# Layer norm of the next superchunk: from between the attention chunks to behind the feed-forward stage, and its transposes behind the output projection

## The chip, the cores and the metric

The kernel runs as one program on the eight cores of one Trainium2 chip. Each core computes one batch element of 8192 tokens by 1024 features, and the cores exchange nothing. The metric is the device time of the slowest core, in microseconds; the median of several executions counts.

## The reference

One transformer-like layer on a normalized input. Per batch element:

```python
xn  = layernorm(x)                                  # mean and variance over 1024 features
q, k, v = xn@wq.T+bq, xn@wk.T+bk, xn@wv.T+bv        # 16 heads of 64
intra = softmax(q k.T / 8) @ v                      # inside each chunk of 128 tokens
inter = softmax(causal(q kmean.T / 8)) @ vmean      # over the means of the chunks so far
attn  = (intra + inter) @ wo.T + bo
ffn   = (gelu(xn@U1@V1 + b1) @ U2) @ V2 + b2        # rank 256, width 4096
out   = x + attn + ffn
```

## The kernel before

A core keeps all weights in SBUF as bf16. The main loop runs over 16 superchunks (`sc`) of 512 tokens, each of four chunks (`cc`, or tiles `st`) of 128 tokens. Each engine works strictly in the order in which the program lists its instructions; each wait is on a counter (`c_t` for TensorE, `c_v` for VectorE, `c_s` for ScalarE). A superchunk goes through these stages:

1. QKV projections (L435, L454), from `xn_fm`, the normalized tokens with features on partitions. ScalarE evicts q and k (L444), VectorE evicts v (L468) into `v_tm`. The first matmul waits for `xn_ready`, the last copy into `xn_fm`.
2. Sums of the next superchunk's tokens (`emit_ln_sums`, L337), means of k and v per chunk.
3. Attention. `emit_p1(cc)` makes scores (L545, L573), exponentiates them on ScalarE (L556, L592) and sums them on VectorE (L560, L597), which ends in `neglse`. `emit_lse_bounce(cc)` transposes `neglse` (L626), and sends it through DRAM and back as rows on GpSimd's DMA queue (L641, L644, L656). `emit_p2_av(cc)` makes the transposed scores with these rows added (L683, L693, L701, L714), exponentiates (L725, L731) and multiplies by v (L757, L781). VectorE copies the result to `attn_fm` (L793). In the order of TensorE, `emit_p1(cc + 2)` follows the product with v of chunk `cc`. The first product with U1 (L813) stands between chunk 0's and chunk 1's first scores.
4. Feed-forward: 32 groups, each of two matmuls with V1 (L853), a Gelu on ScalarE (L861) and two matmuls with U2 (L877), accumulated in banks 6 and 7. VectorE copies the sum into `Q_fm` (L895).
5. Output projection (L909, L919, L926) with the copies of the last step as input: eight groups of 11 matmuls. Its first matmul waits for all that VectorE has done up to the `Q_fm` copies. VectorE adds the residual from `x_buf` (L933) and SyncE stores (L944).

The layer norm of the next superchunk stands between these stages. `emit_ln_tile` normalizes one tile of 128 tokens: ScalarE takes a Square with an accumulated sum (L354), a Ln (L358) and an Exp (L362), and VectorE one scaled copy (L366). The normalized tile is written into `xn_tm`, which is the memory of `v_tm`; so tile `cc` may be written only when chunk `cc`'s product with v is done, and that is its guard, `av_done_prev`. `emit_xnt` then transposes the four tiles on TensorE (L391, 32 small matmuls) in eight groups, and VectorE copies each group into `xn_fm` (L400). Before the change, tile `cc` is emitted behind the product with v of chunk `cc`, and `emit_xnt` between the last U2 matmul and the `Q_fm` copies. Before the first superchunk, the same two functions run alone.

The last superchunk has no successor, so it runs without any of this.

Of the kernel before, what the change touches and what calls it, by code (L numbers as in the profile page):

```python
# [71 lines left out]
def build_nc(nsc=NSC_FULL, debug=False):  # L72
# [98 lines left out]
    c_t = Ctr(nc, "c_t")  # L171
# [144 lines left out]
    kq_guard = (c_t, 0)  # L316
# [4 lines left out]
    av_done_prev = [0]  # L321
# [23 lines left out]
    def emit_ln_tile(scx, st, avg):  # L345
        parx = scx % 2
        xbx = x_buf[:, parx * 4096:(parx + 1) * 4096]
        xt = xbx[:, st * 1024:(st + 1) * 1024]
        xnt = xn_tm[:, st * 1024:(st + 1) * 1024]
        s_sq = stats[:, st * 4 + 1:st * 4 + 2]  # L350
        s_nm = stats[:, st * 4 + 2:st * 4 + 3]
        s_rs = stats[:, st * 4 + 3:st * 4 + 4]
        pm.do("s", (lambda xt=xt, xnt=xnt, s_sq=s_sq, s_nm=s_nm: lambda e:
                    e.activation(xnt, xt, AF.Square, bias=s_nm,  # L354
                                 accum_out=s_sq))(),
              waits=[ln_sums_g[0], avg, c_s.snap()], incs=[(c_s, 1)])
        pm.do("s", (lambda s_sq=s_sq, s_rs=s_rs: lambda e:
                    e.activation(s_rs, s_sq, AF.Ln, bias=cvals[:, 0:1],  # L358
                                 scale=cvals[:, 6:7]))(),
              waits=[c_s], incs=[(c_s, 1)])  # L360
        pm.do("s", (lambda s_rs=s_rs: lambda e:
                    e.activation(s_rs, s_rs, AF.Exp, scale=cvals[:, 1:2]))(),  # L362
              waits=[c_s], incs=[(c_s, 1)])
        sw2 = [c_s.snap()]
        pm.do("v", (lambda xt=xt, xnt=xnt, s_nm=s_nm, s_rs=s_rs: lambda e:
                    e.tensor_scalar(xnt, xt, s_nm, s_rs, ALU.add,  # L366
                                    ALU.mult))(),
              waits=sw2 + [c_v.snap()], incs=[(c_v, 1)])
        return c_v.n
# [8 lines left out]
    def pool_next():  # L378
        bk = pool_i[0]
        pool_i[0] = (bk + 1) % 6  # L380
        return bk

    def emit_xnt(ln_done_x):
        for st in range(4):
            for half in range(2):
                bk = pool_next()
                w = [(c_v, ln_done_x[st]), bank_free[bk]]
                for eci in range(4):
                    ec = half * 4 + eci
                    pm.do("t", (lambda bk=bk, st=st, ec=ec, eci=eci: lambda e:  # L390
                                e.matmul(B[bk][:, eci * 128:(eci + 1) * 128],  # L391
                                         xn_tm[:, st * 1024 + ec * 128:
                                               st * 1024 + ec * 128 + 128],
                                         ident_b[:], start=(eci == 0),
                                         stop=(eci == 3)))(),
                          waits=(w if eci == 0 else ()),
                          incs=([(c_t, 1)] if eci == 3 else ()))
                bank_gen[bk] = c_t.n
                pm.do("v", (lambda bk=bk, st=st, half=half: lambda e:
                            e.tensor_copy(  # L400
                                xn_fm[:, 0:4096].rearrange(
                                    "p (ec f) -> p ec f", ec=8)[
                                    :, half * 4:half * 4 + 4,
                                    st * 128:st * 128 + 128],
                                B[bk][:].rearrange("p (a b) -> p a b", a=4)))(),
                      waits=[(c_t, bank_gen[bk]), xnfm_guard], incs=[(c_v, 1)])
                bank_free[bk] = (c_v, c_v.n)
        return c_v.n

    ln_sums_g[0] = (c_v, emit_ln_sums(0))  # L410
    ln_next = [emit_ln_tile(0, st, (c_t, 0)) for st in range(4)]
    xn_ready_next = emit_xnt(ln_next)

    for sc in range(nsc):
# [412 lines left out]
        for cc in range(4):  # L827
            if cc + 1 < 4:
                nl = emit_p1(cc + 1)
            vm_ready = vm_ready_cc[cc]  # L830
            exp_done_st[0] = {}
            emit_p2_av(cc, flat_v[cc], 0)
            if cc + 1 < 4:
                flat_v[cc + 1] = emit_lse_bounce(cc + 1, nl)
            emit_p2_av(cc, flat_v[cc], 1)
            emit_p2_av(cc, flat_v[cc], 2)
            if sc + 1 < nsc:
                ln_next[cc] = emit_ln_tile(sc + 1, cc,
                                           (c_t, av_done_prev[0]))
        a_guard = (c_t, av_done_prev[0])  # L840
        attn_done_v = c_v.n
        kq_guard = (c_t, c_t.n)
# [45 lines left out]
        q_mm_done = c_t.n  # L888
        hflat_guard = (c_t, q_mm_done)
        if sc + 1 < nsc:  # L890
            xn_ready_next = emit_xnt(ln_next)
        bank_gen[6] = bank_gen[7] = c_t.n
        for rc in range(2):
            pm.do("v", (lambda rc=rc: lambda e:
# [53 lines left out]
            stage_guard[slot] = (d_op[slot], d_op[slot].n)  # L948
        x_guard[par] = (c_v, c_v.n)
        pq_guard = (c_t, c_t.n)  # L950
        attn_guard = (c_v, c_v.n)


# [48 lines left out]
```

How the kernel before makes its waits and increments, by code:

```python
            def run(engine):  # L51
                done = {}
                for (ek, waits, fn, incs) in self.steps:
                    if ek != eng_key:
                        continue
                    for (c, val) in waits:
                        if val > 0 and done.get(id(c), -1) < val:
                            engine.wait_ge(c.h, val)
                            done[id(c)] = val
                    instr = fn(engine)
                    for (c, k) in incs:
                        instr.then_inc(c.h, k)
```

## Time and profile before

| | |
|---|---|
| median of 3 executions | 3471.82 us (3470.91 to 3475.18) |
| profiled execution | 3472.2 us; span of the profiled core 3470.6 us |
| spans of the eight cores | 3459.4 to 3470.6 us |
| busy share | TensorE 69%, ScalarE 35%, VectorE 30%, GpSimd 9% |
| mean granted TensorE clock | 0.788 on the slowest core, 0.791 at most |

The page is of one execution on its slowest core. Busy time is the time in which an engine had an instruction at work; the granted clock is the share of full speed (2.4 GHz) that TensorE was allowed, 0.5 being 1.2 GHz. A bracket in a row of the timeline gives the idle time of the engine ahead of the row, and what ended it.

### The profile page before, as it was taken

To read this page: it belongs to the slowest core of one execution; us is meant where nothing else is said; L and a number is where in the kernel's file an instruction comes from. 1 tells how busy PE (TensorE), PEld (TensorE's weight loads), DVE (VectorE), ACT (ScalarE), POOL (GpSimd) and SP (SyncE) were. 2 spreads that over 40 slices of the span, in tenths; PEclk is the share of its full clock that TensorE was granted. 3 is DMA by queue.
4 is the path that set the end of the run, shared out by engine and by line. 5 is a ranking of instruction groups with operands and counts; after the bars stand their busy time and mean duration, and the time that the engine had idled before them with its cause. 6 is when DMAs were issued, how large, how long until landed. Compare 5 with 4: busy or idle time off the path is not lost.

```text
span 3470.6 us, 41062 instructions; the slowest of 8 cores (3459.4 to 3470.6 us)
## 1 busy us (share of the span) xinstructions
PE 2391.6 (69%) x14243; PEld 1134.9 (33%) x14403; DVE 1055.6 (30%) x2444; ACT 1201.5 (35%) x2080; POOL 298.9 (9%) x558
## 2 busy tenths in 40 slices
PE   1267858677685867768576785857768586785867
PEld 0223323233332324333232433323233232433333
DVE  2433151322315132231523224142331513224141
ACT  0025233252423325242342614334252332614333
POOL 1101010010101001010100101010010100101010
PEclk9986958769596876959688795977869688695978
DMA  7500101001010000101000010100101000010000
GB/s 117 91 1 3 49 3 41 10 2 49 3 49 2 31 20 2 49 2 49 2 19 31 2 49 3 49 2 8 43 2 49 2 20 31 2 49 3 25 2 25
DMA packets 45430, 86.06 MB, mean 25 GB/s; under 512 B 17292, under 2 KB 24108, under 8 KB 44972
## 3 DMA queue, kind: packets, MB, share of 16 engines
q1 hardware_dynamic: 18348, 67.24, 5.3%
q0 software_dynamic: 26880, 16.18, 3.3%
q8 instruction: 120, 1.97, 0.2%
q14 instruction: 82, 0.67, 0.1%
HBM read 62.03 MB, written 34.60 MB: 28 GB/s over the span
## 4 chain that ended last, share of the span: by engine, by line
PE 57%; DVE 19%; issue 9%; ACT 7%; DMA 2%; POOL 1%; DVEq 1%; ACTq 0%; POOLq 0%
PE B L435 13%; PE B L909 8%; PE B L877 7%; PE B L454 7%; PE B L853 6%; DVE kcol L484 4%; DVE z L560 4%; DVE km_fm L489 2%; PE B L813 2%; PE B L693 2%; DVE out_st L933 2%; PE B L683 2%; PE B L757 2%; PE B L919 2%; ACT v_tm L354 2%
## 5 line engine op out<-in xcount | busy, mean ns | idle before, releaser
L909 PE MATMUL B<-woT,attn_fm 128*128 128x512 bf16 x992 | 268.2, 415 | 184.4 <-DVE out_st L933 111.1
L861 ACT ACTIVATE H_rot<-B,b_f 128x512 bf16<-128x512 f32 x512 | 348.3, 687 | 109.6 <-PE B L853 109.4
L444 ACT ACTIVATE q_fm<-B,bq_eff 128x512 bf16<-128x512 f32 x128 | 87.9, 687 | 723.0 <-PE B L435 723.0
L877 PE MATMUL B<-H_rot,U 128*128 128x512 bf16 x1008 | 312.2, 394 | 37.2 <-ACT H_rot L861 35.3
L853 PE MATMUL B<-P_fm,V 128*128 128x512 bf16 x992 | 319.3, 410 | 6.2 <-issue 5.3
L626 PE MATMUL B<-identity,neglse 128*32 128x128 f32 x64 | 23.8, 372 | 416.3 <-DVE neglse L618 416.3
L468 DVE CAST v_tm<-B 128x512 bf16<-128x512 f32 x128 | 88.5, 692 | 632.3 <-PE B L462 632.3
L454 PE MATMUL B<-wvT,xn_fm 128*128 128x512 bf16 x1008 | 239.7, 380 | 0.1
L435 PE MATMUL B<-xn_fm,wqT 128*128 128x512 bf16 x992 | 224.4, 382 | 5.0 <-DVE xn_fm L400 3.4
L435 PE MATMUL B<-xn_fm,wkT 128*128 128x512 bf16 x1008 | 222.8, 379 | 0.8
L400 DVE CAST xn_fm<-B 128x512 bf16<-128x512 f32 x128 | 78.0, 682 | 451.9 <-PE B L391 451.9
L933 DVE TENSOR_TENSOR out_st<-B,x_buf 128x512 f32<-128x512 f32 x128 | 88.5, 692 | 412.5 <-PE B L926 412.5
L909 PEld LDWEIGHTS B<-woT,attn_fm 128*128 128x128 bf16 x1024 | 97.4, 103 | 322.5 <-issue 245.7
L556 ACT ACTIVATE B<-B,cvals 128x512 f32<-128x512 f32 x256 | 157.4, 654 | 115.5 <-PE B L545 115.1
L683 PE MATMUL B<-q_fm,k_fm 64*128 64x128 bf16 x1024 | 147.1, 292 | 67.2 <-DVE z L560 67.2
L521 POOL DMA_DIRECT2D vm_cm<-A1T x32 | 16.0, 499 | 2011.4 <-ACT A1T L516 1882.0
L693 PE MATMUL B<-H_rot,ones 2*128 2x512 bf16 x256 | 147.2, 575 | 53.7 <-DMA Q_fm<-lse_scr 47.8
L725 ACT ACTIVATE A1T<-B 128x512 bf16<-128x512 f32 x256 | 146.5, 591 | 107.3 <-PE B L693 107.3
L793 DVE CAST attn_fm<-B 128x512 bf16<-128x512 f32 x128 | 82.5, 686 | 312.7 <-PE B L781 312.7
L592 ACT ACTIVATE B<-B,cvals 128x8 f32<-128x8 f32 (+42 forms) x128 | 57.8, 452 | 328.0 <-DVE z L560 328.0
L560 DVE TENSOR_REDUCE z<-B 128x4 f32<-128x512 f32 x256 | 164.8, 685 | 17.2 <-ACT B L556 15.7
L484 DVE TENSOR_REDUCE kcol<-k_fm 128x1 f32<-128x128 bf16 x512 | 146.4, 286 | 55.1 <-DVE km_fm L489 3.0
(104 smaller groups left out, 3063.4 us busy)
## 6 DMA issues: line engine op xcount, KB each, us to landing
x_buf<-L_attn_hidden_states SPq DMA_DIRECT2D x16, 2048.0 KB, 9.4
out<-out_st SPq DMA_DIRECT2D x64, 512.0 KB, 2.6
V<-L_ffn_V POOLq DMA_DIRECT2D x1, 2048.0 KB, 24.0
U<-L_ffn_U POOLq DMA_DIRECT2D x1, 2048.0 KB, 40.1
H_rot<-L_attn_wq POOLq DMA_DIRECT2D x8, 256.0 KB, 4.3
H_rot<-L_attn_wk POOLq DMA_DIRECT2D x8, 256.0 KB, 4.1
H_rot<-L_attn_wv POOLq DMA_DIRECT2D x8, 256.0 KB, 3.9
H_rot<-L_attn_wo POOLq DMA_DIRECT2D x8, 256.0 KB, 4.0
```

The costliest lines, as they stand in the source:

```text
L435: e.matmul(B[bk][:], wT[:, ec * 1024 + fc * 128: ec * 1024 + fc * 128 + 128], xn_fm[:, ec * 512:(ec + 1) * 512], start=(ec == 0), stop=(ec ...
L454: e.matmul(B[bk][:], xn_fm[:, ec * 512 + st * 128: ec * 512 + st * 128 + 128], wvT[:, ec * 1024 + half * 512: ec * 1024 + half * 512 + 512 ...
L484: e.reduce_sum(kcol[:], k_fm[:, fc * 512 + cc * 128: fc * 512 + cc * 128 + 128], axis=AX.X))(),
L556: e.activation(B[bk][:], B[bk][:], AF.Exp, bias=cvals[:, 5:6]))(),
L560: e.reduce_sum(z1[:, 4 * g:4 * g + 4], B[bk][:].rearrange("p (a b) -> p a b", a=4), axis=AX.X))(),
L683: cc=cc: lambda e: e.matmul(B[bk][:, qi * 128:(qi + 1) * 128], k_fm[base:base + 64, fc * 512 + cc * 128: fc * 512 + cc * 128 + 128], q_fm[ ...
L693: e.matmul(B[bk][:], o2, fi[:, g * 512:(g + 1) * 512], start=False, stop=True, skip_group_check=True))(),
L853: pm.do("t", (lambda bk=bk, g=g, rc=rc: lambda e: e.matmul(B[bk][:], V1[:, rc * 4096 + g * 128:rc * 4096 + g * 128 + 128], P_fm[:, rc * 51 ...
L861: pm.do("s", (lambda bk=bk, g=g: lambda e: e.activation(H_rot[:, (g % 4) * 512:(g % 4) * 512 + 512], B[bk][:], AF.Gelu_apprx_tanh, bias=b1 ...
L877: pm.do("t", (lambda gq=gq, rc=rc: lambda e: e.matmul(B[6 + rc][:], U2[:, gq * 256 + rc * 128:gq * 256 + rc * 128 + 128], H_rot[:, (gq % 4 ...
L909: e.matmul(B[bk][:], attn_fm[:, ec * 512 + st * 128: ec * 512 + st * 128 + 128], woT[:, ec * 1024 + half * 512: ec * 1024 + half * 512 + 512],
L933: lambda e: e.tensor_tensor(out_st[:, slot * 1024 + half * 512: slot * 1024 + half * 512 + 512], B[bk][:], xb[:, st * 1024 + half * 512: s ...
```

## The change

The layer norm tiles are no longer emitted inside the loop over chunks. All four are emitted together behind the last U2 matmul, where `emit_xnt` stood, under the guard `kq_guard` (the TensorE count at the end of attention). `emit_xnt` moves behind the output projection. No instruction is added or removed; the number of tiles, banks and copies is the same.

```diff
             emit_p2_av(cc, flat_v[cc], 1)
             emit_p2_av(cc, flat_v[cc], 2)
-            if sc + 1 < nsc:
-                ln_next[cc] = emit_ln_tile(sc + 1, cc,
-                                           (c_t, av_done_prev[0]))
         a_guard = (c_t, av_done_prev[0])
...
         hflat_guard = (c_t, q_mm_done)
         if sc + 1 < nsc:
-            xn_ready_next = emit_xnt(ln_next)
+            ln_next = [emit_ln_tile(sc + 1, st, kq_guard) for st in range(4)]
         bank_gen[6] = bank_gen[7] = c_t.n
...
         pq_guard = (c_t, c_t.n)
+        if sc + 1 < nsc:
+            xn_ready_next = emit_xnt(ln_next)
         attn_guard = (c_v, c_v.n)
```

## Rows read from the trace of the kernel before

**Rows 1.** The page, busy time and share of the span by engine.

```profile
PE 2391.6 (69%) x14243; PEld 1134.9 (33%) x14403; DVE 1055.6 (30%) x2444; ACT 1201.5 (35%) x2080; POOL 298.9 (9%) x558
```

**Rows 2.** Windows: start:end, length, busy by engine, granted clock; superchunks 6 and 15.

```profile
core 0: us, PE busy (x) PEld busy (x) DVE busy (x) ACT busy (x) POOL busy (x), PEclk, DMA share, GB/s
1493.30:1548.90 55.60, 41.25 (x394) 24.13 (x395) 20.23 (x40) 29.62 (x60) 13.20 (x24) 0.56 0.02 4
1548.90:1580.30 31.40, 28.90 (x129) 12.65 (x131) 2.10 (x3) 24.97 (x37) 0.00 (x0) 0.95 0.00 1
1580.30:1587.20 6.90, 1.93 (x32) 1.75 (x31) 6.07 (x10) 0.00 (x0) 0.00 (x0) 0.91 0.00 0
...
3351.20:3406.90 55.70, 41.75 (x394) 24.93 (x395) 19.61 (x38) 25.55 (x48) 13.20 (x24) 0.56 0.02 4
```

**Rows 3.** Timeline, superchunk 14: start, length, engine, line, what it did.

```profile
3182.53 1.29 DVE L793 CAST attn_fm<-B 128x512 bf16<-128x512 f32 x2 [4.07 <-PE B L781]
...
3185.58 1.28 DVE L560 TENSOR_REDUCE z<-B 128x4 f32<-128x512 f32 x2
...
3197.35 1.29 DVE L793 CAST attn_fm<-B 128x512 bf16<-128x512 f32 x2 [4.08 <-PE B L781]
...
3207.35 1.29 DVE L793 CAST attn_fm<-B 128x512 bf16<-128x512 f32 x2 [6.86 <-PE B L781]
...
3209.52 1.28 ACT L861 ACT_TABLE_LOAD   x1
3210.81 1.84 ACT L861 ACTIVATE H_rot<-B,b_f 128x512 bf16<-128x512 f32 x3
```

**Rows 4.** Timeline, superchunk 15, the same places.

```profile
3369.05 1.29 DVE L793 CAST attn_fm<-B 128x512 bf16<-128x512 f32 x2 [4.08 <-PE B L781]
...
3370.28 1.29 DVE L560 TENSOR_REDUCE z<-B 128x4 f32<-128x512 f32 x2
...
3382.13 1.29 DVE L793 CAST attn_fm<-B 128x512 bf16<-128x512 f32 x2 [4.08 <-PE B L781]
...
3395.24 1.29 DVE L793 CAST attn_fm<-B 128x512 bf16<-128x512 f32 x2 [4.08 <-PE B L781]
...
3406.74 1.29 DVE L793 CAST attn_fm<-B 128x512 bf16<-128x512 f32 x2 [10.21 <-PE B L781]
...
3408.91 1.84 ACT L861 ACTIVATE H_rot<-B,b_f 128x512 bf16<-128x512 f32 x3
```

**Rows 5.** Timeline, superchunk 6, from the last Gelu to the output projection.

```profile
1578.86 0.69 ACT L861 ACTIVATE H_rot<-B,b_f 128x512 bf16<-128x512 f32 x1 [0.18 <-PE B L853]
...
1580.62 4.87 DVE L400 CAST xn_fm<-B 128x512 bf16<-128x512 f32 x8 [28.52 <-PE B L391]
...
1585.41 1.28 DVE L895 CAST Q_fm<-B 128x512 bf16<-128x512 f32 x2
...
1587.21 3.19 PE L909 MATMUL B<-woT,attn_fm 128*128 128x512 bf16 x7 [4.78 <-DVE Q_fm L895]
```

**Rows 6.** Timeline, the four layer norm tiles ahead of the first superchunk.

```profile
172.14 1.28 ACT L354 ACT_TABLE_LOAD   x1 [172.14 <-DVE stats L340]
173.44 1.15 ACT L354 ACTIVATE v_tm<-x_buf,stats 128x1024 bf16<-128x1024 f32 x1
...
182.32 0.81 DVE L366 TENSOR_SCALAR v_tm<-x_buf,stats 128x1024 bf16<-128x1024 f32 x1 [1.39 <-ACT stats L362]
```

**Rows 7.** Windows, columns as above: output projections of superchunks 0, 6, 15; all 16.

```profile
365.10:394.00 28.90, 22.09 (x87) 8.21 (x88) 4.89 (x8) 0.00 (x0) 0.00 (x0) 0.96 0.14 55
...
1587.20:1619.00 31.80, 24.84 (x88) 8.79 (x89) 4.94 (x8) 0.00 (x0) 0.00 (x0) 0.86 0.13 50
...
3438.20:3466.70 28.50, 20.81 (x86) 7.96 (x88) 4.86 (x8) 0.00 (x0) 0.00 (x0) 1.00 0.14 56
sum 483.50, PE 371.30 PEld 135.30 DVE 78.51 ACT 0.00 POOL 0.00; mean PE 23.21 PEld 8.46 DVE 4.91 ACT 0.00 POOL 0.00
```

**Rows 8.** Timeline, superchunk 6's last residual add and superchunk 7's first matmuls.

```profile
1618.73 6.65 PE L435 MATMUL B<-xn_fm,wqT 128*128 128x512 bf16 x29
1618.90 0.69 DVE L933 TENSOR_TENSOR out_st<-B,x_buf 128x512 f32<-128x512 f32 x1 [2.89 <-PE B L926]
```

## The prediction

> **What bounds the kernel now.** I read the page first, then the superchunks through the windows view, then the timeline around the four places where the change touches the order.
>
> The page says that no engine is full: TensorE is busy 69% of the span, ScalarE 35%, VectorE 30% [rows 1]. So the time is a chain that hands work from engine to engine, and an edit is priced by what it does to that chain, not by busy time. The windows show three kinds of stretch [rows 2]. In attention (55.60 us) TensorE is busy for 41.25 us, but at a granted clock of 0.56, that is mostly at 1.2 GHz; the chain goes from scores to exponentials to sums to rows and back. In feed-forward TensorE is busy 28.90 of 31.40 us, and sets the pace. Between the last U2 matmul and the output projection lie 6.90 us in which VectorE is busy 6.07 us and TensorE 1.93 us: VectorE sets it, with eight copies into `xn_fm` and two into `Q_fm`. The output projection and QKV, again TensorE's, follow with nothing between them: QKV's first matmul starts at 1618.73, even before the last residual add at 1618.90 [rows 8].
>
> The reader should note one gift of this kernel: superchunk 15 has no successor and so runs without layer norm tiles. Its attention is the changed kernel's attention, already in the trace of before. And ahead of superchunk 0 the four tiles run back to back, as they will in the changed kernel.
>
> **The change, part by part, for each of the 15 superchunks that have a successor.**
>
> *Tiles out of attention, gain.* With a tile in the way, VectorE's first sum of the next scores (L560) starts 3185.58 - 3182.53 = 3.05 us after the attention copies begin [rows 3]; without, 3370.28 - 3369.05 = 1.23 us [rows 4]. That is 1.82 us later, because ScalarE takes the tile ahead of the next exponentials, and VectorE the scaled copy ahead of the sum. The distance from one chunk's copies to the next says the same: 14.82 us with [rows 3], 13.08 and 13.11 us without [rows 4], a difference of 1.71 to 1.74. This holds for the two gaps in which scores of a later chunk wait behind a tile (chunks 0 to 1 and 1 to 2). I take 1.8 each, 3.6 us; bounds 3.4 and 3.8. The cover to watch is the trip of `neglse` through DRAM, on GpSimd's queue: it would be late next. In superchunk 15 it isn't the bound of these two gaps.
>
> *The third gap, nothing.* From chunk 2 to 3 no scores follow, and the tile lies beside that trip. The gap is 10.00 us with a tile [rows 3] and 11.50 us without [rows 4]. I see no way in which the tile's absence costs; I take 0 and keep +1.5 as the bad end.
>
> *The fourth tile, gain.* The first Gelu starts 3210.81 - 3207.35 = 3.46 us after the copies [rows 3], and 2.17 us without the tile [rows 4]: 1.3 us gained. It is less than a tile because the table load, which ran right behind the tile, then waits for the first V1 matmuls.
>
> *Tiles behind feed-forward, cost.* ScalarE is strictly in order, so nothing of the tiles can start before Gelu 32 has ended, at 1578.86 + 0.69 = 1579.55 [rows 5], though their guard was met long before. Then comes the block that ran ahead of superchunk 0: table load at 172.14, last scaled copy on VectorE ending at 182.32 + 0.81 = 183.13, together 10.99 us [rows 6]. The two `Q_fm` copies are behind it on VectorE, and the output projection waits for those. So 1579.55 + 10.99 + 1.28 for the copies + 0.52 from their end to the first matmul (1585.41 + 1.28 to 1587.21) gives 1592.34; less 0.08 that neighbours on VectorE overlap (two attention copies of 0.69 take 1.29), 1592.26. It was 1587.21. Cost 5.05 us. Nothing hides any of it: TensorE has no work left but what waits for the same copies. The eight `xn_fm` copies that filled this place before are already out of the difference.
>
> One rule weighed. The load of 1.28 us is followed by the Gelu at once: 3209.52 + 1.28 = 3210.80, Gelu at 3210.81 [rows 3]. The Trainium skill (ScalarE: Activation LUTs, "What ACT_TABLE_LOAD costs") adds a drain and puts a switch at about 2.66 us. By that, the moved load would cost 1.38 us more in each superchunk, and the forecast would be some 21 us higher, near 3620; the trace disagrees so far.
>
> The count of loads doesn't change: the one ahead of the next attention's first exponential moves to here, onto the path, and its old place was beside VectorE's means of k.
>
> *Transposes behind the output projection, cost.* The 32 transposes are short and run beside the copies. VectorE's last residual add ends at 1618.90 + 0.69 = 1619.59 [rows 8]. The eight `xn_fm` copies take 4.87 us [rows 5], to 1624.46, and QKV starts 0.52 later, at 1624.98, instead of 1618.73 [rows 8]. Cost 6.25 us. No DMA is issued by any moved step; the store of the last tile and the load of the next tokens wait for residual adds alone, so SyncE's queue keeps its order and is a little early.
>
> *The clock at the two restarts.* The output projection takes 28.5 us at full clock, in superchunk 15, where no transposes stand ahead of it [rows 7]. The other fifteen take (483.5 - 28.5) / 15 = 30.33 us, a loss of 1.83 us each; nine lie at 28.9 to 29.7 and six at 31.5 to 31.8. So a stop of 4.78 us on TensorE [rows 5] is enough for it to restart at 1.2 GHz some of the time. Stops now come in two places. Ahead of the output projection it is 12 us instead of 7, with no transposes in it: I take 2.6 us of loss (between the mean 1.8 and the worst 3.3), +0.8, bounds -1.4 and +1.5. Ahead of QKV there was none; now TensorE finishes the transposes some two copies before VectorE's end and stands still for about 4 us. Nearest row: the same 4.78 us stop, loss 0.4 to 3.3. I take +1.3, less than the mean since the stop is shorter, bounds 0 and +3.3.
>
> *Sum.* -3.6 + 0 - 1.3 + 5.05 + 6.25 + 0.8 + 1.3 = +8.5 us. Times 15 is +127.5. The profiled execution took 3472.2 us, which is 0.4 above the median shown; so 3599.7, say 3600 us.
>
> Low end, all together: -3.8 - 1.3 + 5.05 + 6.25 - 1.4 + 0 = +4.8, 3544 us. High end: -3.4 + 1.5 - 1.3 + 5.05 + 6.25 + 1.5 + 3.3 = +12.9, 3666 us.
>
> **The rivals.**
>
> *The restarts are cheap.* The clock stays up or recovers at once. Nine of fifteen output projections lost 1.2 us or less [rows 7], which speaks for it; the longer stop without transposes speaks against. The terms are then -1.4 and 0: +4.8 to +6.8, 3544 to 3575 us.
>
> *The restarts are dear.* Both lose about 3.3 us: +1.5 and +3.3, or +11.2, 3640 us; with delays of the third gap up to 3666. Six of fifteen [rows 7] speak for it. The Trainium skill (TensorE: Matmul & The Clock Gate, "HAM oscillation") says that idle gaps between bursts make each burst start at the lower clock; taken strictly that makes every restart slow, and this rival gives its time.
>
> *Attention's gain is given back.* The rows' trip through DRAM becomes the bound of the first two gaps and the 3.6 us don't come: +12.1, 3654 us. Superchunk 15 speaks against it [rows 4]. Its exponentials are the longest of all, though, so earlier superchunks have a tighter race.
>
> *The other side: attention wins the full clock.* With the tiles gone TensorE stands still less in attention, and could be granted 2.4 GHz there. Its 41.25 us busy at 0.56 [rows 2] would shrink by 41.25 x 0.44 = 18 us; the case decides, and the kernel gets faster, from the point where 8.5 / 18, just under half, of that lies on the chain. With 60% of it, -2.3 us each, 3437 us. Against it stands superchunk 15's own attention: without tiles, granted 0.56 all the same [rows 2].
>
> **How the numbers follow.** Forecast as summed, 3575 to 3625: 0.60. Cheap restarts: 0.14. Dear restarts, 3625 to 3666: 0.17. Attention's gain given back: 0.04. Full clock in attention: 0.03. Something that cancels out: 0.02. The time is that of the forecast, 3600. A range from 3550 to 3650 leaves out the other side, what cancels out, the given-back case and the outer tips of the two clock cases, together under 0.2. About 0.2%, some 7 us, is what a measurement of this kernel can tell from no change; faster 0.03, within it 0.02, slower 0.95.
>
> **What the changed profile would show.** Right: attention copies about 1.8 us closer in the first two gaps of every superchunk and unchanged in the third; first Gelu 2.2 us behind the last attention copies; a table load right behind the last Gelu, four tiles in some 11 us, and TensorE idle about 12 us ahead of the output projection; QKV starting about 5.4 us (4.87 + 0.52) after the last residual add ends; output projections and the first QKV groups with part of their time at 0.5. Wrong: TensorE starting the output projection less than 10 us after U2's end, a Gelu-to-Square load missing, QKV's first matmul beside the residual adds, or attention at a clock well above 0.6. The prediction fails most easily in the two clock terms, which move the total by up to 80 us and which only short stops support.

## The result, and the profile after

The changed kernel is slower: 3580 to 3591 us against 3469 to 3489 us, ratio 1.0318 with a 95% interval of 1.0301 to 1.0336. The forecast was 3600 us, range 3550 to 3650. Executions in which one die ran at a lower clock are left out of every ratio and time here, so a plain median over all executions would differ.

The page of the changed kernel, busy time by engine, and its costliest TensorE group of the output projection (line numbers behind L834 are lower by three than in [rows 1]):

```profile
PE 2419.4 (68%) x14243; PEld 1137.6 (32%) x14403; DVE 1055.8 (29%) x2444; ACT 1204.9 (34%) x2080; POOL 298.1 (8%) x558
...
L906 PE MATMUL B<-woT,attn_fm 128*128 128x512 bf16 x992 | 269.1, 416 | 292.1 <-DVE Q_fm L892 176.6
```

The counts of instructions are those of [rows 1]. ScalarE's and VectorE's busy time moved by less than 4 us in a span that grew by 109. TensorE's busy time grew by 27.8 us for the same matmuls, at a mean granted clock of 0.777 against 0.788; the rest of the extra time is idle time. The last figure says where much of it is: TensorE waited 176.6 us for the `Q_fm` copies (72.4 before).

Windows of superchunk 6 after: attention from U1 on, feed-forward, the stop ahead of the output projection, the projection, the stop ahead of QKV, QKV.

```profile
core 6: us, PE busy (x) PEld busy (x) DVE busy (x) ACT busy (x) POOL busy (x), PEclk, DMA share, GB/s
1534.50:1587.20 52.70, 42.66 (x394) 24.47 (x395) 17.89 (x37) 24.11 (x48) 13.20 (x24) 0.53 0.03 4
1587.40:1619.10 31.70, 30.81 (x125) 12.87 (x126) 1.12 (x2) 23.66 (x34) 0.00 (x0) 0.89 0.00 1
1619.10:1630.80 11.70, 0.04 (x1) 0.02 (x1) 4.45 (x6) 8.36 (x17) 0.00 (x0) 0.61 0.00 0
1630.80:1661.50 30.70, 23.18 (x90) 8.58 (x92) 4.89 (x8) 0.00 (x0) 0.00 (x0) 0.92 0.13 52
1661.50:1667.20 5.70, 1.90 (x32) 1.60 (x29) 5.52 (x9) 0.00 (x0) 0.00 (x0) 0.91 0.59 148
1667.20:1716.00 48.80, 47.36 (x197) 19.60 (x202) 5.71 (x9) 10.99 (x16) 0.00 (x0) 0.94 0.11 37
```

Set against [rows 2], attention is 2.9 us shorter, at a clock of 0.53, not higher. The stop ahead of the output projection went from 6.90 to 11.70 us, with TensorE busy for 0.04 us of it, and a second stop of 5.70 us stands ahead of QKV, in which VectorE is busy for 5.52.

The timeline of the same superchunk answers to [rows 3, 4] (its first row is chunk 1's copies):

```profile
1564.99 1.29 DVE L793 CAST attn_fm<-B 128x512 bf16<-128x512 f32 x2 [4.04 <-PE B L781]
1566.22 1.29 DVE L560 TENSOR_REDUCE z<-B 128x4 f32<-128x512 f32 x2
...
1577.27 1.29 DVE L793 CAST attn_fm<-B 128x512 bf16<-128x512 f32 x2 [4.05 <-PE B L781]
1587.23 1.29 DVE L793 CAST attn_fm<-B 128x512 bf16<-128x512 f32 x2 [8.67 <-PE B L781]
...
1588.11 1.28 ACT L858 ACT_TABLE_LOAD   x1 [2.36 <-PE B L850]
1589.40 1.84 ACT L858 ACTIVATE H_rot<-B,b_f 128x512 bf16<-128x512 f32 x3
```

VectorE's first sum follows the copies by 1.23 us, chunk 1's copies are 12.28 us ahead of chunk 2's, chunk 3's come 9.96 us later, and the first Gelu 2.17 us after them. The stop ahead of the projection, answering to [rows 5, 6]:

```profile
1617.71 0.69 ACT L858 ACTIVATE H_rot<-B,b_f 128x512 bf16<-128x512 f32 x1 [0.18 <-PE B L850]
1618.49 1.15 ACT L354 ACTIVATE v_tm<-x_buf,stats 128x1024 bf16<-128x1024 f32 x1
...
1619.81 1.28 ACT L358 ACT_TABLE_LOAD   x1
1621.11 0.39 ACT L358 ACTIVATE stats<-stats,cvals 128x1 f32<-128x1 f32 x1
...
1628.65 0.81 DVE L366 TENSOR_SCALAR v_tm<-x_buf,stats 128x1024 bf16<-128x1024 f32 x1 [1.39 <-ACT stats L362]
1629.38 1.28 DVE L892 CAST Q_fm<-B 128x512 bf16<-128x512 f32 x2
1630.81 3.57 PE L906 MATMUL B<-woT,attn_fm 128*128 128x512 bf16 x8 [11.67 <-DVE Q_fm L892]
```

The tiles begin as the last Gelu ends, and the last scaled copy ends 11.06 us later (1629.46 - 1618.40). The eight matmuls after the stop take 3.57 us. The stop ahead of QKV, answering to [rows 8]:

```profile
1661.45 0.69 DVE L930 TENSOR_TENSOR out_st<-B,x_buf 128x512 f32<-128x512 f32 x1 [2.89 <-PE B L923]
1662.06 5.00 DVE L400 CAST xn_fm<-B 128x512 bf16<-128x512 f32 x8
1662.29 1.72 PE L391 MATMUL B<-identity_b,v_tm 128*128 128x128 bf16 x28 [0.62 <-DVE out_st L930]
...
1667.21 1.01 PE L435 MATMUL B<-xn_fm,wqT 128*128 128x512 bf16 x2 [3.19 <-DVE xn_fm L400]
```

The clock terms, by the last lines of the windows view: QKV of superchunks 1 to 15 before, then after; then the 16 output projections after (before: [rows 7]); then feed-forward from the first Gelu of superchunks 0 to 14 before, and after.

```profile
sum 689.20, PE 668.93 PEld 282.96 DVE 95.68 ACT 164.88 POOL 0.00; mean PE 44.60 PEld 18.86 DVE 6.38 ACT 10.99 POOL 0.00
...
sum 441.80, PE 421.66 PEld 186.44 DVE 0.00 ACT 326.47 POOL 0.00; mean PE 28.11 PEld 12.43 DVE 0.00 ACT 21.76 POOL 0.00
```

```profile
sum 724.30, PE 702.98 PEld 291.19 DVE 85.19 ACT 164.88 POOL 0.00; mean PE 46.87 PEld 19.41 DVE 5.68 ACT 10.99 POOL 0.00
...
sum 490.10, PE 374.27 PEld 138.44 DVE 78.01 ACT 0.00 POOL 0.00; mean PE 23.39 PEld 8.65 DVE 4.88 ACT 0.00 POOL 0.00
...
sum 421.90, PE 406.65 PEld 178.30 DVE 0.00 ACT 335.86 POOL 0.00; mean PE 27.11 PEld 11.89 DVE 0.00 ACT 22.39 POOL 0.00
```

The first fence holds QKV and feed-forward before (689.20, 441.80), the second QKV, projections and feed-forward after (724.30, 490.10, 421.90). QKV lost 35.1 us, the projections 6.6, and feed-forward gained 19.9.

Cut at fixed places of the timeline, each superchunk splits without remainder. Mean us over superchunks 0 to 14 on the slowest core of each profiled execution, here with the first four experiments (told below):

| from, to | before | after | transposes only | tiles only | no tiles | fillers |
|---|---|---|---|---|---|---|
| QKV to sums of v | 46.09 | 48.26 | 47.75 | 46.12 | 46.09 | 46.03 |
| to first U1 matmul | 33.59 | 33.74 | 33.30 | 33.17 | 33.19 | 33.30 |
| to copies of chunk 0 | 17.52 | 17.67 | 18.32 | 17.84 | 17.87 | 18.00 |
| chunk 0 to 1 | 14.26 | 12.37 | 14.27 | 12.37 | 12.36 | 12.37 |
| chunk 1 to 2 | 14.21 | 12.39 | 14.20 | 12.38 | 12.39 | 12.40 |
| chunk 2 to 3 | 10.34 | 10.34 | 10.37 | 10.37 | 10.32 | 10.38 |
| to first Gelu | 3.47 | 2.17 | 3.47 | 2.17 | 2.18 | 2.18 |
| to end of U2 | 29.45 | 28.14 | 29.61 | 28.51 | 28.52 | 28.65 |
| stop ahead of projection | 6.90 | 11.68 | 1.57 | 16.46 | 6.55 | 11.67 |
| projection | 29.43 | 29.90 | 27.40 | 29.36 | 29.22 | 27.29 |
| to next QKV | 0.68 | 6.52 | 6.51 | 0.68 | 0.68 | 6.51 |
| whole superchunk | 205.94 | 213.17 | 206.77 | 209.43 | 199.36 | 208.78 |

After less before is 7.23 us, times 15 is 108.5, of the 108.8 by which the spans differ.

One border of the before column lies too late. A projection group starts with eight matmuls, and the first group of [rows 5] shows seven: in the trace of this core the first record is missing in superchunks 0 to 14, so the stop seems longer and the projection shorter by one matmul. Core 1 of the same execution has all eight, in superchunk 6:

```profile
1582.10 1.27 DVE L895 CAST Q_fm<-B 128x512 bf16<-128x512 f32 x2
...
1583.52 3.12 PE L909 MATMUL B<-woT,attn_fm 128*128 128x512 bf16 x8 [4.40 <-DVE Q_fm L895]
```

There the first matmul follows the copies by 0.15 us, as after the change, and not by the 0.52 of [rows 5]; on the six cores of before that have all eight the mean stop is 6.57 us. Put right by the mean difference of 0.33, before's stop is 6.57 and its projection 29.76, so the change added 5.11 to the stop and 0.14 to the projection, and the 6.6 us of the 16 projection windows become some 1.7. In the same way the first U1 matmul is missing in the before and after columns and not in the others, which moves 0.4 us from their third row into their second; taken together the two rows are 51.11 before and 51.41 after.

### The profile page after: what moved, and what is told of

Its sections match the earlier page's. It is cut to its first block, busy times and chain, and to the rows that moved or that the text cites. A ratio compares the mean times of both kernels' runs of the same rounds, so it can differ in the third digit from the quotient of the medians.

```text
span 3579.4 us, 41017 instructions; the slowest of 8 cores (3567.5 to 3579.4 us)
## 1 busy us (share of the span) xinstructions
PE 2419.4 (68%) x14243; PEld 1137.6 (32%) x14403; DVE 1055.8 (29%) x2444; ACT 1204.9 (34%) x2080; POOL 298.1 (8%) x558
## 4 chain that ended last, share of the span: by engine, by line
PE 55%; DVE 19%; issue 8%; ACT 8%; DMA 2%; POOL 1%; DVEq 1%; ACTq 0%; POOLq 0%
PE B L435 13%; PE B L906 8%; PE B L454 6%; PE B L850 6%; PE B L874 6%; DVE kcol L484 4%; DVE z L560 4%; DVE out_st L930 2%; PE B L813 2%; DVE km_fm L489 2%; PE B L693 2%; ACT v_tm L354 2%; PE B L683 2%; PE B L757 2%; PE B L916 2%
## 5 line engine op out<-in xcount | busy, mean ns | idle before, releaser
L906 PE MATMUL B<-woT,attn_fm 128*128 128x512 bf16 x992 | 269.1, 416 | 292.1 <-DVE Q_fm L892 176.6
L874 PE MATMUL B<-H_rot,U 128*128 128x512 bf16 x1008 | 301.8, 383 | 17.1 <-ACT H_rot L858 15.2
L850 PE MATMUL B<-P_fm,V 128*128 128x512 bf16 x992 | 308.9, 398 | 6.2 <-issue 5.3
L435 PE MATMUL B<-xn_fm,wqT 128*128 128x512 bf16 x992 | 257.3, 421 | 55.5 <-DVE xn_fm L400 51.4
L366 DVE TENSOR_SCALAR v_tm<-x_buf,stats 128x1024 bf16<-128x1024 f32 x64 | 52.0, 813 | 549.4 <-ACT stats L362 549.4
L435 PEld LDWEIGHTS B<-xn_fm,wqT 128*128 128x128 bf16 x1024 | 108.1, 107 | 199.8 <-issue 104.8
```

The costliest lines, as they stand in the source:

```text
L435: e.matmul(B[bk][:], wT[:, ec * 1024 + fc * 128: ec * 1024 + fc * 128 + 128], xn_fm[:, ec * 512:(ec + 1) * 512], start=(ec == 0), stop=(ec ...
L850: pm.do("t", (lambda bk=bk, g=g, rc=rc: lambda e: e.matmul(B[bk][:], V1[:, rc * 4096 + g * 128:rc * 4096 + g * 128 + 128], P_fm[:, rc * 51 ...
L874: pm.do("t", (lambda gq=gq, rc=rc: lambda e: e.matmul(B[6 + rc][:], U2[:, gq * 256 + rc * 128:gq * 256 + rc * 128 + 128], H_rot[:, (gq % 4 ...
L906: e.matmul(B[bk][:], attn_fm[:, ec * 512 + st * 128: ec * 512 + st * 128 + 128], woT[:, ec * 1024 + half * 512: ec * 1024 + half * 512 + 512],
```

## The experiments

Each ratio is to the kernel before, run again beside the experiment.

**Transposes alone.** From before, only `emit_xnt` moves.

```diff
         hflat_guard = (c_t, q_mm_done)
-        if sc + 1 < nsc:
-            xn_ready_next = emit_xnt(ln_next)
...
         pq_guard = (c_t, c_t.n)
+        if sc + 1 < nsc:
+            xn_ready_next = emit_xnt(ln_next)
```

> Only the transposes move behind the output projection; the tiles stay between the attention chunks. By my sum, per superchunk: the stop ahead of the output projection shrinks from 6.90 to 1.53 us (-5.4) and the projection keeps full clock (-1.8), the stop ahead of QKV grows by 5.8 and QKV loses 2.2 to the clock: +0.9, times 15 about +13, near 3487 us. Rival A, the transposes' new place is pure cost (their old place gave nothing back): +8 each, 3590 us. Rival B, the place doesn't matter at all: within 5 us of before.

Measured: 3485 to 3497 us, ratio 1.0051 (1.0032 to 1.007). Both rivals fall, and the whole superchunk is 0.83 us longer, as summed. Alone, moving the transposes is a trade: the old stop shrinks by 5.33 us and the projection gets its full clock back (-2.03), the new stop costs 5.83 and QKV's slow start 1.66 (table). But these four add up to 0.13 only. Another 0.51 came between the sums of v and chunk 0's copies and 0.16 in feed-forward; no run explains them, so that the sum came out so near is partly luck.

**Tiles alone.** From the changed kernel, `emit_xnt` goes back in front of the `Q_fm` copies, behind the tiles.

```diff
             ln_next = [emit_ln_tile(sc + 1, st, kq_guard) for st in range(4)]
+            xn_ready_next = emit_xnt(ln_next)
...
-        if sc + 1 < nsc:
-            xn_ready_next = emit_xnt(ln_next)
```

> Only the tiles move behind U2; the transposes stay between them and the Q_fm copies. By my sum, per superchunk: attention -3.7, first Gelu -1.3, feed-forward clock -1.3, the stop ahead of the output projection from 6.90 to 11.68 + 4.87 = 16.6 (+9.7), clock of the projection +0.5: +3.9, times 15 about +58, near 3531 us. Rival, the eight copies hide between the scaled copies of the tiles (VectorE idles 1.39 us between them): +2 at most, 3440 to 3500 us.

Measured: 3520 to 3522 us, ratio 1.0137 (1.0119 to 1.0155). The stop is 16.46 us; the copies do not slip between the tiles, since VectorE has all four scaled copies ahead of them:

```profile
1606.38 0.81 DVE L366 TENSOR_SCALAR v_tm<-x_buf,stats 128x1024 bf16<-128x1024 f32 x1 [1.39 <-ACT stats L362]
1607.11 4.87 DVE L400 CAST xn_fm<-B 128x512 bf16<-128x512 f32 x8
...
1611.90 1.28 DVE L893 CAST Q_fm<-B 128x512 bf16<-128x512 f32 x2
```

The halves do not add up: the tiles alone cost 3.5 us a superchunk and the transposes alone 0.8, yet together they cost 7.2. The table shows why. The transposes alone took the old stop away, and with it the projection's slow restart (27.40 us); with the tiles in that place both are back (29.90). With before's border put right, all of the missing 2.9 us lies in the projection: +2.50 with the transposes already moved, -0.40 without. Against the tiles alone, the change's second stop costs 1.1 us more of standing still and 2.1 more in QKV.

**No tiles.** From before, the four tiles are left out of the loop, so from superchunk 1 on the transposes take what lies in `v_tm`, and no layer norm is computed.

```diff
             if sc + 1 < nsc:
-                ln_next[cc] = emit_ln_tile(sc + 1, cc,
-                                           (c_t, av_done_prev[0]))
+                ln_next[cc] = c_v.n
```

> The layer norm tiles are left out of the loop altogether (the transposes take whatever lies in v_tm), all else as before. It prices the gain alone: by the changed kernel's trace -3.7 in the first two attention gaps, -1.3 at the first Gelu, -1.3 in feed-forward, together -6.3, times 15 = -95, near 3378 us. If the feed-forward term is not the tiles' doing but came with the later stops of the change, only -5.0 each: 3398 us.

Measured: 3370 to 3373 us, ratio 0.9709 (0.9688 to 0.973). The gaps and the first Gelu fall as in the changed kernel, and feed-forward by 0.93 of its 1.31. Single cores differ here: over all eight the mean feed-forward is 29.44 us before, 28.26 after and 28.27 in this run. So attention's gain and feed-forward's belong to the tiles' absence, whatever is done with them. The time is somewhat below the forecast; the projection is 0.5 us shorter than before's 29.76, which was not expected and no run explains. Between the chunks the tiles cost 6.6 us a superchunk in all.

**Fillers.** The changed kernel, with matmuls whose result nobody reads, 50 into bank 0 behind U2 and 14 into bank 7 ahead of QKV.

```diff
+    def emit_filler(bk, k):
+        for i in range(k):
+            pm.do("t", (lambda bk=bk, i=i: lambda e: e.matmul(
+                        B[bk][:], ident_b[:], woT[:, i % 8 * 512:i % 8 * 512 + 512],
...
             ln_next = [emit_ln_tile(sc + 1, st, kq_guard) for st in range(4)]
+            emit_filler(0, 50)
...
             xn_ready_next = emit_xnt(ln_next)
+            emit_filler(7, 14)
```

> The changed kernel with 50 filler matmuls (128x512, result unused) in the stop ahead of the output projection and 14 in the stop ahead of QKV. If the restarts at 1.2 GHz are what the two clock terms cost, the projection falls from 29.9 to 27.6 us and QKV from 48.3 to 46.0, -4.5 each, near 3518 us with the stops themselves as long as in the changed kernel. If the time is lost in the copies and not in the clock, the time stays at 3586 or rises.

Measured: 3507 and 3510 us, ratio 1.0102 (1.0081 to 1.0124), which is some 75 us below the changed kernel for more work; 3518 was expected. QKV of superchunks 1 to 15, then the 16 projections, windows view:

```profile
390.60:436.60 46.00, 44.92 (x201) 18.95 (x202) 5.73 (x9) 10.99 (x16) 0.00 (x0) 1.00 0.08 33
...
sum 688.90, PE 673.12 PEld 282.82 DVE 85.21 ACT 164.93 POOL 0.00; mean PE 44.87 PEld 18.86 DVE 5.68 ACT 11.00 POOL 0.00
...
356.90:384.90 28.00, 21.21 (x92) 8.18 (x92) 4.86 (x8) 0.00 (x0) 0.00 (x0) 1.00 0.14 57
...
sum 450.80, PE 339.32 PEld 130.22 DVE 78.20 ACT 0.00 POOL 0.00; mean PE 21.21 PEld 8.14 DVE 4.89 ACT 0.00 POOL 0.00
```

The granted clock is 1.00 in each, QKV is back at before's 689, and the projections are 39.3 us below after's 490.1, while both stops are as long as in the changed kernel (11.67 and 6.51). So the time lost in them was lost to restarts at 1.2 GHz. The 39.3 us are far more than the change had added to the projections, since before's projections restarted slowly too.

**Q_fm copies first.** The changed kernel, with the `Q_fm` copies listed ahead of the tiles.

```diff
-        if sc + 1 < nsc:
-            ln_next = [emit_ln_tile(sc + 1, st, kq_guard) for st in range(4)]
...
             bank_free[6 + rc] = (c_v, c_v.n)
+        if sc + 1 < nsc:
+            ln_next = [emit_ln_tile(sc + 1, st, kq_guard) for st in range(4)]
```

> The changed kernel with the two Q_fm copies listed ahead of the four tiles. The output projection can then start 1.5 us after U2. By my account its second group still waits: each group waits for the residual add of the one before, and that add now stands behind the tiles' scaled copies on VectorE, some 10.4 us after U2. So one group of 2.9 to 3.6 us is saved of the 11.7, times 15: 3530 to 3545 us. Rival, the Q_fm copies were the only thing held up and the rest runs beside: the whole stop of 10.1 us is saved, 3435 us.

Measured: 3564 to 3572 us, ratio 1.0269 (1.0254 to 1.0284). Both expectations missed. The copies do run at once, but the first group still waits, for the last scaled copy:

```profile
1622.94 1.29 DVE L890 CAST Q_fm<-B 128x512 bf16<-128x512 f32 x2 [30.48 <-PE B L874]
...
1632.35 0.81 DVE L366 TENSOR_SCALAR v_tm<-x_buf,stats 128x1024 bf16<-128x1024 f32 x1 [1.39 <-ACT stats L362]
1633.31 1.01 PE L906 MATMUL B<-woT,attn_fm 128*128 128x512 bf16 x2 [10.47 <-DVE v_tm L366]
```

I had put the blanket wait only on the second group. The wait is `(c_v, c_v.n)`: all that is listed for VectorE so far, tiles included, for the first group too. Only the 1.2 us of the copies is saved.

**Copies first, and a wait for what is read.** As above, and a group waits for its bank and the `Q_fm` copies.

```diff
+        q_copied = c_v.n
...
-                w = [(c_v, attn_done_v), (c_v, c_v.n), bank_free[bk]]
+                w = [(c_v, attn_done_v), (c_v, q_copied), bank_free[bk]]
```

> The changed kernel with the Q_fm copies ahead of the tiles, and the projection's groups waiting for their bank and the Q_fm copies only. If the wait for all of VectorE's work was what exposed the tiles, TensorE starts 1.5 us after U2 and fills four banks (11.6 us) while VectorE does the tiles; the stop goes (-10.1), the projection takes 20 to 22 us instead of 29.9, the transposes' stop and QKV's slow start stay: about -19 each against the changed kernel, near 3300 us. If the tiles hold up the projection through the banks all the same, over 3400 us.

Measured: 3273 to 3281 us, ratio 0.9437 (0.9416 to 0.9457). In its trace the stop is 1.54 us, and on core 3 eleven of fifteen projections take 20.0 us. The moved copies and one narrower wait turn the changed kernel from 3.2% slower into 5.6% faster. Part of it is before's own idle time (about 1.0 us per group, a wait for the residual add just ahead), so it isn't all owed to the tiles: in the last two experiments below the narrow wait is worth some 115 of the 309 us that it and the copies bring here. The kernel before with nothing but the narrow wait was not run; by that difference, an estimate, it would take some 3360 us, and the tiles' move would then gain and not cost.

**Tiles and transposes beside the projection.** `Q_fm` copies first; tiles and, behind each, its transposes (banks 4 and 5) between the residual adds; a group waits for its bank and for VectorE up to the latest `Q_fm` copy or residual add (`v_out`).

```diff
-                w = [(c_v, attn_done_v), (c_v, c_v.n), bank_free[bk]]
+                w = [(c_v, attn_done_v), (c_v, v_out), bank_free[bk]]
...
+            if sc + 1 < nsc and st < 3:
+                for tl in ((0,), (1, 2), (3,))[st]:
+                    ln_next[tl] = emit_ln_tile(sc + 1, tl, kq_guard)
+                xn_ready_next = emit_xnt(ln_next, ((0,), (1, 2), (3,))[st], (4, 5))
```

> Tiles and transposes are listed between the residual adds (tile 0 behind step 0, tiles 1 and 2 behind step 1, tile 3 behind step 2, transposes in banks 4 and 5), Q_fm copies first, and a group waits for the adds alone. If it was the place in VectorE's order that exposed the work, both stops go: from before, attention and Gelu -3.7 - 1.3 - 1.3, old stop -5.4, clock of the projection -1.8, back +0.5: -13.0, times 15 = -195, near 3278 us. If the tiles' work costs its time wherever it stands (ScalarE and VectorE contend with the projection), the projection is longer by 5 us or more: over 3350 us.

Measured: 3411 to 3420 us, ratio 0.9833 (0.9819 to 0.9848). Both stops are gone, but the projection takes 37.1 us:

```profile
753.36 0.81 DVE L366 TENSOR_SCALAR v_tm<-x_buf,stats 128x1024 bf16<-128x1024 f32 x1
...
754.32 1.01 PE L391 MATMUL B<-identity_b,v_tm 128*128 128x128 bf16 x8 [1.86 <-DVE v_tm L366]
...
755.12 3.18 PE L905 MATMUL B<-woT,attn_fm 128*128 128x512 bf16 x8
```

TensorE stands 1.86 us for the scaled copy, because the transposes are listed right behind the group that ended, and the eight matmuls after take 3.18 us instead of 1.89. Two more such waits, of 2.23 and 1.87 us, follow in this superchunk. The forecast missed and the rival's number came true, but by another cause than contention, as the next run shows.

**One group later.** The same, with scaled copies of tiles 0 to 2 behind the second residual add, of tile 3 behind the third, and one tile's transposes behind each of the third to sixth groups. The wait is that of the run above.

```diff
...
+                hf = 2 * st + half
+                if sc + 1 < nsc:
+                    for tl in {1: (0, 1, 2), 2: (3,)}.get(hf, ()):
+                        ln_next[tl] = emit_ln_tile(sc + 1, tl, kq_guard)
+                    if 2 <= hf < 6:
+                        xn_ready_next = emit_xnt(ln_next, (hf - 2,), (4, 5))
```

> As the kernel with tiles beside the projection, but nothing on TensorE is listed right behind the VectorE work that it needs: scaled copies of tiles 0 to 2 behind the second residual add, of tile 3 behind the third, and one tile's transposes behind each of groups 2 to 5. If TensorE's waits for the scaled copies, and the slow restarts after them, made the projection 37.1 us instead of 27.3, it comes down to 29 (32 transposes at about 0.06 us are left): -7.8 each, near 3300 us. If ScalarE's or VectorE's own time beside the projection made it, it stays near 3418 us.

Measured: 3265 to 3266 us, ratio 0.9398 (0.9381 to 0.9415). Windows, first projection and the sum of 16:

```profile
350.40:378.40 28.00, 23.46 (x122) 9.85 (x123) 12.94 (x20) 6.86 (x15) 0.00 (x0) 1.00 0.14 57
...
sum 450.70, PE 372.65 PEld 155.85 DVE 198.88 ACT 102.94 POOL 0.00; mean PE 23.29 PEld 9.74 DVE 12.43 ACT 6.43 POOL 0.00
```

With all tiles and all transposes inside, the projections take 450.7 us, as in the filler run without them (450.8), so ScalarE's and VectorE's work beside them was not what made 37.1 us. The whole work fits into the idle time between groups.

**In QKV and feed-forward.** Sums and Squares give way to VectorE's batch-norm statistics during QKV, (`emit_stats`), with one Ln and one Exp for four tiles (`emit_rstd`); scaled copies at the start of feed-forward, transposes in banks 0 and 1 behind groups 8, 12, 16 and 20 of it.

```diff
-            ln_sums_g[0] = (c_v, emit_ln_sums(sc + 1))
...
+            emit_stats(sc + 1)
...
+            emit_rstd()
...
+            ln_next = [emit_ln_copy(sc + 1, st, kq_guard) for st in range(4)]
...
+            if sc + 1 < nsc and g in (8, 12, 16, 20):
+                xn_ready_next = emit_xnt(ln_next, ((g - 8) // 4,), (0, 1))
```

> Statistics by VectorE's batch-norm instructions during QKV (the sums of the next superchunk, 6.3 us ahead of the means of k, fall away), one Ln and one Exp for four tiles on ScalarE beside QKV, scaled copies and transposes (banks 0 and 1) during feed-forward, where VectorE is idle. From before: sums -6.3, attention and Gelu -3.7 - 1.3 - 1.3, old stop -5.4, clock -1.8, transposes on a busy TensorE +2: -17.8, times 15 = -267, near 3205 us. If feed-forward can't take the transposes without stalls, it grows by 5 us or more: over 3250 us.

Measured: 3205 to 3207 us, ratio 0.9229 (0.9214 to 0.9245). By the timeline the stretch from the sums of v to U1 falls from 33.59 to 26.80 us, the stop to 1.53, the projection to 27.22, and feed-forward grows to 30.41, 1.9 more than without tiles.

**The same with the narrow wait.** The diff of the wait is the one shown above.

> As the kernel before it, and a group of the output projection waits only for its bank and the Q_fm copies, no longer for the residual add just ahead (about 1.0 us of idle TensorE in each of seven groups, here of all 16 superchunks). -7 each more: near 3095 us. If the residual adds or the stores then set the pace, less than half of that: over 3150 us.

Measured: three executions at 3090 to 3092 us and one, the profiled one, at 3121; ratio 0.892 (0.888 to 0.8959). It beats both kernels by 11% and 14%. The projection takes 19.96 us; its groups follow with no wait for the adds:

```profile
1634.83 1.89 PE L950 MATMUL B<-woT,attn_fm 128*128 128x512 bf16 x8 [1.54 <-DVE Q_fm L935]
...
1637.40 1.90 PE L950 MATMUL B<-woT,attn_fm 128*128 128x512 bf16 x8
```

## Why the prediction was right, point by point

The direction, the mechanism and the size held: +8.5 us a superchunk forecast, +7.2 measured.

*Attention's gaps:* -3.6 forecast, -3.71 measured, inside the bounds. Superchunk 15 was a true preview [rows 4]. *Third gap:* 0 and 0.00. The 11.50 us in superchunk 15, which set the bad end, was a single case: the changed kernel's superchunk 15 takes 10.29. *First Gelu:* -1.3 and -1.30.

*Stop ahead of the projection:* 5.05 forecast; 4.78 by the table and 5.11 with before's border put right. The block of [rows 6] gave 10.99 us, and took 11.06. *Stop ahead of QKV:* 6.25 and 5.84. Here the 0.52 us of [rows 5] did harm: it is 0.15 us of hand-off and one matmul that has no record. Ahead of the projection it cancelled out, since the start that it was set against, 1587.21, has the same matmul missing; ahead of QKV it did not. There the copies end at 1667.06 and QKV starts at 1667.21.

*The table load:* on the path, 1.28 us, with no drain: load at 1619.81, Ln at 1621.11. The Trainium skill (ScalarE: Activation LUTs, "What ACT_TABLE_LOAD costs") would have it near 2.66; the trace doesn't agree. It stood between the first Square and the Ln, not ahead of the Square as I had written; the sum is the same.

*Clock of the projection:* +0.8 and +0.14. I had taken 2.6 us of loss for the changed kernel, and against the 27.40 us of the transposes-only run it lost 2.50. But before lost 2.36 already (29.76 against 27.40), where I had read 1.83 from windows that start one matmul late. *Clock of QKV:* +1.3 and +2.17, the mis-sized term on the cost side. I had discounted the shorter stop; but behind a stop of 3.19 us ten of the fifteen later QKVs took 48.6 to 48.9 us and five 47.3 to 47.5, against 45.95 before: 1.3 to 2.9 us lost, none spared. On all eight cores 106 of 120 lost time, and the mean loss was 1.98 us. The filler run shows that it is all clock: there all 120 took 45.9 to 46.0. The "HAM oscillation" section of the Trainium skill (TensorE: Matmul & The Clock Gate), that bursts behind gaps start slow, agrees with the trace better than my discount did.

*What the sum lacked:* feed-forward got 1.31 us faster. Before, TensorE stood still between the first V1 matmuls and the late first Gelu, and part of feed-forward ran at the lower clock; with the Gelu 1.3 us earlier 12 of 15 ran from first Gelu to end in 27.8 us. TensorE's busy time for the same matmuls fell by 15.0 of the 19.9 us, so it is mostly clock. The run without tiles shows that the tiles' absence brings it; that the earlier Gelu is the reason is argued from the traces, not tested by itself. The stretch from the sums of v to chunk 0's copies also grew by 0.30, unexplained.

*Luck in the total:* the misses have opposite signs. The projection's clock (0.66), the stop ahead of QKV (0.41) and feed-forward (1.31) came out lower than summed, QKV's clock (0.87) and the 0.30 higher, so the total is nearer than its parts.

*The rivals:* attention's clock was 0.53, so the full clock never came; the first two gaps fell by all of the forecast, so the rows' trip through DRAM never bound them; the restarts cost 2.3 us together, neither nothing nor the 4.8 of the dear case. Two figures of the working don't follow from its terms: with terms of -1.4 and 0 the cheap case is +5.0 and not up to +6.8, and the two clock terms' bounds span 6.2 us, or 93 us in all, and not 80. Neither moves the forecast. My sentence that nothing hides the tiles was right for the kernel as listed, and the last runs show that it is the listing and a wait wider than its need, not the work, that made it so.

## What to carry to other kernels

Work that is moved between two stages is exposed in full if the next stage starts by waiting for all that an engine was given: price it from the last thing queued ahead, and narrow the wait to what the stage reads. Here, with the `Q_fm` copies listed first, such a wait took the changed kernel from 3.2% above the kernel before to 5.6% below it. Look for a pass of the loop that lacks the work in question, and for one in which it runs alone; between them they priced the stops and gaps of this change to within half a microsecond. Count the matmuls in a row before you take its start for the start of a group: a missing record looks like a hand-off. A gap in TensorE's stream costs its length and then, in most cases, a slow restart, here behind a gap of 3.2 us as well as of 11.7, so count the stops and not only their sum.

## What the runs showed of the hardware that I had not expected

Filling the stops with 64 useless matmuls per superchunk made the kernel some 75 us faster, though no stop became shorter: the clock stayed at 1.00 in the projection and the QKV behind them, and 39 us came back in the projections and 35 in QKV. And VectorE's copies and ScalarE's tiles beside a projection that keeps TensorE busy cost it nothing that the windows show: 450.7 us for 16 projections with them, 450.8 without.
